# Layer 0's causal mask products in row halves instead of quarters of the array

## Chip, cores and metric

The kernel runs on one core of a Trainium2 chip. The metric is the device time of one execution in microseconds; the kernel before takes 479.67 us (median of three runs, 479.43 to 479.78).

## What is computed

Two transformer layers on x of shape (2, 1024, 128). Only the attention of layer 0 matters here: 16 heads of 8 channels, a causal mask, and a bias that falls linearly with distance.

```python
x = x + attn0(xn) + ffn0(xn)          # xn = layernorm(x)
# attn0, for each batch and head:
att = q @ k.T / sqrt(8) + slope * (s - t for s <= t, -inf for s > t)
att = softmax(att, axis=-1)
y = att @ v                           # then a projection
x = x + attn1(xn) + ffn1(xn)          # layer 1: linear attention, gated experts
```

The softmax needs, for each row of scores, its largest value after the mask. The kernel computes these maxima in a separate pass over the scores and then computes the scores again, transposed, with the maxima subtracted.

## The kernel before

Every engine has its own instruction stream, written out by hand in program order; semaphores tie them together. There is no scheduler: the order on an engine is the order in which the code emits it.

Layer 0's attention runs over 8 groups (2 batches by 4 groups of 4 heads), each in 10 steps, 80 steps in all. A step of TensorE has two halves. In each half it computes the scores of two heads (`scores`, L719) and one "item" beside them, and at the end of the step it multiplies the probabilities of the step before with the values (`pv`, L737). ScalarE takes the exponential of each head's scores (L1517), GpSimd zeroes the upper triangle of the probabilities (L1671). Scores have three banks of PSUM, so the fourth head of a step waits for the exponential of the first.

Most items are maxima items: for a pair of heads and one of nine rounds, `max_piece` (L601) computes untransposed scores of both heads into two banks, one for each head, and VectorE reduces them to row maxima in one instruction (L1189). Two pairs of banks alternate, so an item waits for the reduction of the item before the last. Other items (transposes, the front projections of layer 1, and so on) take turns with them.

In five of the nine rounds one or two of the four 128-column blocks lie on the diagonal and need the causal mask. There `max_done` adds, by products that accumulate into the same banks, a constant matrix of 0 and -1e30 (L615). This gives 80 groups of four products; in 32 groups they have 128 columns, in 48 groups 256.

How a product sits in the array is set by its operands. Scores and maxima products have 55 and 52 rows that start at row 0 or at row 64, and 128 columns of weights: two such products, one in each half of the rows, can run side by side. `pv` has 128 rows and strips of 16 columns. The four mask products of a group have 64 rows and 64 columns each: a quarter of the array, with output rows 0 to 63 or 64 to 127 of the bank (`h`), from the upper or lower half of the rows (`odd`, one for each head).

Masks and identity come with one load (L456) near the start of SyncE's queue. TensorE waits for it once, ahead of its first item.

Of the kernel before, what the change touches and what calls it, by code (L numbers as in the profile page):

```python
# [18 lines left out]
BF16 = mybir.dt.bfloat16  # L19
# [4 lines left out]
P = 128  # L24
# [19 lines left out]
HALF = P // 2  # L44
# [145 lines left out]
def build(nc, x, w, wright, consts, alibi_q, alibi_k, masks, chosen, out):  # L190
    alibi_q, alibi_k, masks, chosen = (v.bitcast(BF16) for v in (alibi_q, alibi_k, masks, chosen))
    with ExitStack() as ctx:
        def sb(name, shape, dt=F32, c=ctx):
            return c.enter_context(nc.sbuf_tensor(name, shape, dt))

        def sem(name):
            return ctx.enter_context(nc.semaphore(name))

        PS = ctx.enter_context(nc.psum_tensor("PS", [P, 8, 512], F32))
# [17 lines left out]
        l0 = ExitStack()  # L217
# [25 lines left out]
        masks_sb = sb("masks_sb", [P, 3, P], BF16, l0)  # L243
        ident_b, causal_b = masks_sb[:, 0, :], masks_sb[:, 1:3, :]
        small = sb("small", [P, 13], F32, l0)
        pick = sb("pick", [P, 2, PAIRS, 4, P], BF16, l0)
        fixed = sb("fixed", [P, T], BF16, l0)
        l0.close()


# [43 lines left out]
        s_masks = sem("s_masks")  # L294
# [152 lines left out]
        def _(sp):  # L447
            xt = x.rearrange("(n p) c -> p n c", p=P)
            for i in range(NSPAN):
# [3 lines left out]
                if i == 1:  # L453
                    sp.dma_start(pick[:, :, :, :].rearrange("p o q a c -> p (o q a c)"), chosen[:, 0:16 * P]).then_inc(s_pick, 16)
                    sp.dma_start(fixed[:, :], chosen[:, 16 * P:]).then_inc(s_pick, 16)
            sp.dma_start(masks_sb[:, :, :], masks).then_inc(s_masks, 16)  # L456
            sp.dma_start(w_sb[:, FRONT:MID], w[:, FRONT:MID]).then_inc(s_mid, 16)
            for b in range(B):
                sp.dma_start(q_scr[b, :, 0:ALIBI_ROWS, :], alibi_q).then_inc(s_scr_fixed, 16)
                for r0, r1, k0 in ((0, ALIBI_ROWS, 0), (MAX_K, EXP_K, ALIBI_ROWS)):  # L460
                    rows = alibi_k[k0:k0 + r1 - r0].rearrange("(o r) t -> o r t", o=1)
# [86 lines left out]
        def _(pe):  # L548
            mm, tr = nc.tensor.matmul, nc.tensor.transpose
# [16 lines left out]
            for i in FIRST:  # L566
                pe.wait_ge(s_xn, TPS * (i + 1))
                for j in range(TPS):
                    last = tr(PS[:, i, P * j:P * j + P], xn[:, TPS * i + j, :], W["ident"])
                last.then_inc(s_xt_ps, 1)  # L570
            pe.wait_ge(s_wq, 2)
            for m in range(NSPAN):
# [2 lines left out]
                mm(PS[:, FRONT_BANK[m], :], W["attn"][:, C * n:C * n + C], xnT[:, SPAN * i:SPAN * i + SPAN],  # L575
                   start=True, stop=True).then_inc(s_qk, 1)
            pe.wait_ge(s_pick, 32)
            pe.wait_ge(s_masks, 16)

            def weights_of(m):  # L580
                return W["k1"][:, P * m:P * m + P] if m < 2 else W["q1"][:, P * (m - 2):P * (m - 2) + P]
# [1 line left out]
            def max_ready(k):  # L583
                _, n, u = ITEMS[k]
                slot = n % OP_SLOTS
                pair, r = MAX_OF[u]
                if n == 0 and r == 0:
                    for w_, it in enumerate(ITEMS):
                        if it[0] == "prep" and it[2] // 2 == pair:
                            used(pe, w_)  # L590
                elif u == 0:
                    pe.wait_ge(s_op[slot], OP_EACH * (n // OP_SLOTS + (slot > 0)))


            def max_piece(k, t, odd):
                _, n, u = ITEMS[k]
                slot, ring = n % OP_SLOTS, 3 + 2 * (k % 2)
                pair, r = MAX_OF[u]
                i, j, nb, at = ROUNDS[r][t]
                rows = rows_of(odd, MAX_K)  # L600
                return mm(PS[:, ring + odd, P * at:P * (at + nb)], q_op[rows, slot, pair, P * i:P * i + P],  # L601
                          k_op[rows, slot, pair, P * j:P * (j + nb)], start=(t == 0), stop=(not OWN[r]),
                          skip_group_check=True)

            def max_done(k, last):
                _, _, u = ITEMS[k]
                ring = 3 + 2 * (k % 2)
                own = OWN[MAX_OF[u][1]]
                if own:
                    cols = slice(own[0], own[-1] + 1, max(1, own[-1] - own[0]))  # L610
                    for h in range(2):
                        for odd in range(2):
                            rows = slice(HALF * odd, HALF * odd + HALF)
                            ps = PS[HALF * h:HALF * h + HALF, ring + odd, :].rearrange("p (b c) -> p b c", c=P)
                            last = mm(ps[:, cols, :], ident_b[rows, rows],  # L615
                                      causal_b[rows, h:h + 1, :].broadcast_to([HALF, len(own), P]),
                                      start=False, stop=True, skip_group_check=True)
                last.then_inc(s_item, 1)


# [1 line left out]
            def scores_beside(s, heads, k):  # L622
                for odd in (1, 0):
                    scores(s, [heads[1 - odd]])
                    if odd:
                        used(pe, k - 2)
                        max_ready(k)
                    for t in range(len(ROUNDS[MAX_OF[ITEMS[k][2]][1]])):
                        last = max_piece(k, t, odd)
                max_done(k, last)  # L630

            def item(k):
# [14 lines left out]
                elif kind == "max":  # L647
                    max_ready(k)
                    for t in range(len(ROUNDS[MAX_OF[u][1]])):
                        for odd in range(2):  # L650
                            last = max_piece(k, t, odd)
                    max_done(k, last)
                elif kind != "turn":
                    o = PS[:, ring:ring + 2, :]
# [1105 lines left out]
def _layer_0_constants():  # L1760
    import numpy as np
    bf = lambda v: (v.astype(np.float32).view(np.uint32) >> 16).astype(np.uint16)
    t = np.arange(T)
    coarse, fine = t // 4 * 4, t % 4
    one = np.ones(T)
    k_rows = np.stack([coarse, fine, one, one, one, one, one])
    q_rows = np.stack([[s * one, s * one, -s * coarse, -s * fine] for s in 0.5 ** np.arange(1, H0 + 1)])
    row = np.arange(P)
    later = np.where(row[None, :] > row[:, None], -1e30, 0.0)
    masks = np.stack([np.eye(P), np.tile(later[:HALF], (2, 1)), np.tile(later[HALF:], (2, 1))], axis=1)  # L1770
    chosen = np.zeros((P, 2, PAIRS, 4, P))
    for h in range(GH):
        pair, at = h // 2, HALF * (h % 2)
        for d in range(D0):
            for j, product in enumerate(PRODUCTS):
                for o in range(2):
                    chosen[D0 * h + d, o, pair, product[o], at + ALIBI_ROWS + D0 * j + d] = 1.0
        for r in range(ALIBI_ROWS):
            chosen[ALIBI_ROWS * h + r, 0, pair, 3, at + r] = 1.0
            chosen[ALIBI_ROWS * GH + r, 1, pair, 3, at + r] = 1.0  # L1780
        for r in range(3):
            chosen[ALIBI_ROWS * (GH + 1) + r, 1, pair, 3, at + MAX_K + r] = 1.0
    fixed = np.zeros((P, T))
    fixed[0:ALIBI_ROWS * GH] = q_rows[0:GH].reshape(-1, T)
    fixed[ALIBI_ROWS * GH:ALIBI_ROWS * (GH + 1) + 3] = k_rows
    return bf(q_rows), bf(k_rows), bf(masks), bf(np.concatenate([chosen.reshape(P, -1), fixed], axis=1))
# [41 lines left out]
```

## Time and profile before

| what | us |
|---|---|
| median of the timed runs | 479.67 |
| the profiled execution: span from its first to its last instruction | 479.1 |
| TensorE busy | 421.0 |
| VectorE busy | 347.2 |
| ScalarE busy | 267.8 |
| GpSimd busy | 191.0 |

The profiled execution has no time of its own beside the span; the timed runs take 0.6 us more than it. The 80 steps of layer 0's attention fill the span from about 45 to 294 us, the last of them beside the start of layer 1, and the mask products lie between 23.7 and 252.4 us. TensorE's busy times overlap, because products in different parts of the array run together and their ends are modelled; so what a product costs is read from the distance between starts.

### The profile page before, as it was taken

The page shows a single profiled execution, that of the slowest core. Times are in us where ns is not written, and L with a number is a line of the kernel's source. Part 1 is how long each engine was busy: PE and PEld are TensorE (multiplying, and loading weights), DVE is VectorE, ACT ScalarE, POOL GpSimd, SP SyncE. Part 2 cuts the span into 40 slices and gives each one's busy share as a digit, 9 for nine tenths or more (in the row PEclk, how much of TensorE's full clock was granted, in tenths as well). Part 3 has the DMA queues.
Part 4 walks back from the last instruction along what each step waited for, and adds up shares of the span by engine and source line. Part 5 has one row for each costly group of instructions (what it writes and reads, how often), then busy time and mean ns, then how long its engine had stood idle before and what let it go on. Part 6 is the DMA issues. An engine that isn't in the chain of part 4 may idle for free.

```text
span 479.1 us, 10844 instructions
## 1 busy us (share of the span) xinstructions
PE 421.0 (88%) x4272; PEld 190.3 (40%) x4272; DVE 347.2 (72%) x595; ACT 267.8 (56%) x596; POOL 191.0 (40%) x281
## 2 busy tenths in 40 slices
PE   2798899889898888988989797998999999989995
PEld 1254222224232332332323233544555546455764
DVE  5767879878889878888795766698954981875540
ACT  2556467876886657776775652456632351354331
POOL 3004342625232220322303119279865665395220
PEclk9999579999999989999999899999999999999999
DMA  8462061431510301103000023022021301220000
GB/s 253 146 193 75 1 199 67 150 89 29 191 38 3 74 2 36 41 2 74 2 2 2 3 78 142 1 100 100 25 90 39 117 28 63 77 79 3 2 24 23
DMA packets 19095, 31.96 MB, mean 67 GB/s; under 512 B 2544, under 2 KB 7120, under 8 KB 18724
## 3 DMA queue, kind: packets, MB, share of 16 engines
q1 hardware_dynamic: 19044, 31.27, 20.2%
q8 instruction: 34, 0.56, 0.5%
q14 instruction: 17, 0.14, 0.1%
HBM read 13.23 MB, written 8.06 MB: 44 GB/s over the span
## 4 chain that ended last, share of the span: by engine, by line
PE 43%; DVE 25%; POOL 12%; issue 6%; ACT 6%; DMA 4%; SPq 2%; DVEq 0%; ACTq 0%; POOLq 0%
DVE pmax L1189 14%; PE PS L737 8%; PE PS L956 6%; POOL qr L1658 5%; PE PS L719 5%; ACT prob L1517 4%; PE PS L601 4%; POOL xn L1710 2%; DMA k_op<-k_scr 2%; PE PS L615 2%; POOL vdec L1693 2%; PE PS L925 2%; PE PS L684 2%; PE PS L852 1%; SPq L494 1%
## 5 line engine op out<-in xcount | busy, mean ns | idle before, releaser
L1517 ACT ACTIVATE prob<-PS 128x512 f32<-128x512 f32 (+1 forms) x320 | 157.8, 560 | 76.1 <-PE PS L719 75.1
L1189 DVE TENSOR_REDUCE pmax<-PS 128x8 f32<-128x1024 f32 x144 | 170.7, 1220 | 39.6 <-PE PS L615 30.6
L1671 POOL TENSOR_SCALAR_AFFINE_SELECT prob<-prob 128x512 f32<-128x512 f32 x64 | 40.0, 637 | 167.9 <-ACT prob L1517 167.9
L719 PE MATMUL PS<-q_op,k_op 55*128 55x512 bf16 (+3 forms) x384 | 95.3, 339 | 7.1 <-ACT prob L1517 4.6
L601 PE MATMUL PS<-k_op,q_op 52*128 52x512 bf16 (+3 forms) x384 | 80.1, 343 | 12.0 <-DVE pmax L1189 8.6
L737 PE MATMUL PS<-prob,vaug 128*16 128x512 f32 (+3 forms) x768 | 80.8, 509 | 2.7 <-POOL prob L1671 1.7
L719 PEld LDWEIGHTS PS<-q_op,k_op 55*128 55x128 bf16 x384 | 26.5, 95 | 86.4 <-ACT prob L1517 65.0
L1710 POOL TENSOR_TENSOR xn<-state,c_sb 128x512 f32<-128x512 f32 x28 | 29.2, 1043 | 43.0 <-DVE state L1383 35.0
L1658 POOL TENSOR_TENSOR qr<-qr,turned 128x512 f32<-128x512 f32 x32 | 42.9, 1364 | 3.4 <-DMA turned<-by_sin 3.4
L1383 DVE TENSOR_TENSOR state<-PS,xn 128x512 f32<-128x512 f32 x28 | 19.2, 685 | 30.3 <-PE PS L938 26.3
L601 PEld LDWEIGHTS PS<-k_op,q_op 52*128 52x128 bf16 x384 | 21.7, 95 | 30.8 <-DVE pmax L1189 22.7
L852 PE MATMUL PS<-xnT,w_sb 128*128 128x512 f32 x60 | 31.7, 627 | 2.1 <-DVE by_sin L1234 2.1
L1545 ACT ACTIVATE vdec<-vk,c_sb 128x64 f32<-128x64 f32 x128 | 32.3, 335 | 0.5
L1584 ACT COPY oT<-PS 128x512 f32<-128x512 f32 x32 | 17.2, 589 | 27.2 <-PE PS L925 27.1
L956 PE MATMUL PS<-oT,w_sb 128*128 128x256 f32 (+1 forms) x160 | 29.2, 341 | 1.2 <-ACT oT L1584 1.2
L1234 DVE TENSOR_TENSOR by_sin<-PS,c_sb 128x512 f32<-128x512 f32 x40 | 27.2, 680 | 2.8 <-DMA turned<-by_sin 2.8
L1230 DVE TENSOR_TENSOR qr<-PS,c_sb 128x512 f32<-128x512 f32 x32 | 21.9, 685 | 8.6 <-PE PS L852 6.0
L956 PEld LDWEIGHTS PS<-oT,w_sb 128*128 128x128 f32 x160 | 25.3, 191 | 6.7 <-issue 3.0
L1534 ACT COPY vk<-PS 128x512 f32<-128x512 f32 x16 | 9.4, 586 | 32.8 <-PE PS L863 32.8
L737 PEld LDWEIGHTS PS<-prob,vaug 128*16 128x16 f32 x768 | 14.6, 96 | 25.8 <-issue 14.8
L1693 POOL TENSOR_TENSOR vdec<-vk,c_sb 128x256 f32<-128x256 f32 x32 | 20.0, 647 | 11.0 <-ACT vk L1534 11.0
L615 PE MATMUL PS<-masks_sb 64*64 64x256 bf16 (+1 forms) x320 | 23.5, 284 | 0.0
(191 smaller groups left out, 540.2 us busy)
## 6 DMA issues: line engine op xcount, KB each, us to landing
turned<-by_sin SPq DMA_DIRECT2D x80, 128.0 KB, 2.0
k_op<-k_scr SPq DMA_DIRECT2D x14, 220.0 KB
q_op<-q_scr SPq DMA_DIRECT2D x14, 208.0 KB
c_sb<-const_dram SPq DMA_DIRECT2D x1, 2060.0 KB, 7.2
w_sb<-w_dram SPq DMA_DIRECT2D x1, 1876.5 KB, 7.7
q_scr<-part_a SPq DMA_DIRECT2D x6, 256.0 KB, 3.3
k_scr<-part_a SPq DMA_DIRECT2D x6, 256.0 KB, 3.6
q_scr<-part_b SPq DMA_DIRECT2D x6, 256.0 KB, 3.5
```

The source lines that it names most:

```text
L601: return mm(PS[:, ring + odd, P * at:P * (at + nb)], q_op[rows, slot, pair, P * i:P * i + P], k_op[rows, slot, pair, P * j:P * (j + nb)], ...
L615: last = mm(ps[:, cols, :], ident_b[rows, rows], causal_b[rows, h:h + 1, :].broadcast_to([HALF, len(own), P]), start=False, stop=True, ski ...
L719: last = mm(PS[:, (GH * s + h) % ST_BANKS, at:at + nn], k_op[rows, slot, h // 2, P * j:P * j + P], q_op[rows, slot, h // 2, P * i0:P * i0 ...
L737: last = mm(PS[STRIP * h:STRIP * h + VW, 7, c0:c0 + nn], vaug[:, TPB * b + j, g * GH + h, :], prob[:, s % P_SLOTS, h, at:at + nn], start=( ...
L852: mm(bank01(("p", i, m)), weights_of(m), xnT[:, SPAN * i:SPAN * i + SPAN], start=True, stop=True).then_inc(s_pj, 1)
L956: last = mm(of_half(ps, s), wo[:, C * kt:C * kt + C], of_half(oT[:, i % 2, kt, :], s), start=False, stop=(chunks.stop == TPS and s == 1 an ...
L1189: vec.tensor_reduce(pmax[:, of_pair, at:at + TPS], both.rearrange("p a (b c) -> p a b c", c=P), AX.X, ALU.max).then_inc(done, 1)
L1517: sca.activation(prob[:, s % P_SLOTS, h, 0:UNIT_W[u]], PS[:, k % ST_BANKS, 0:UNIT_W[u]], ACT.Exp).then_inc(s_exp, 1)
L1545: sca.mul(vdec[:, c % 2, g, h % HPG, :], vk[:, c % 2, D1 * g:D1 * g + D1], K["kdec"][:, h:h + 1]).then_inc(s_vd_a, 1)
L1658: po.tensor_tensor(dst, dst, turned[:, n % TURN_SLOTS, :], ALU.add).then_inc(done, 1)
L1671: po.affine_select(out=blk, in_=blk, compare_op=ALU.is_ge, fill=0.0, base=0, pattern=[[0, GH], [1, P]], channel_multiplier=-1).then_inc(s_ ...
L1710: po.tensor_tensor(faded, state[:, u % STATES, :, :], fade, ALU.mult).then_inc(s_faded, 1)
```

## The change

The mask of a group is still added by four products, but each now has 64 rows and 128 columns of weights. The two of `h = 0` add to all 128 output rows: the mask of rows 0 to 63 of the block through an identity that puts it there, and zero to the others. The two of `h = 1` do so for rows 64 to 127, and only in columns 64 to 127 of each block, since the mask of these rows is zero in the columns before. For half of the products the identity has to send the row half in which they are to the other half of the output; a second matrix, `crossed_b`, the identity rolled by 64 columns, does that. It is a fourth block of the constant array, comes with a load of its own, and lies at the end of layer 0's buffers.

```diff
+        crossed_b = sb("crossed_b", [P, P], BF16, l0)
...
-            sp.dma_start(masks_sb[:, :, :], masks).then_inc(s_masks, 16)
+            sp.dma_start(masks_sb[:, :, :], masks[:, 0:3, :]).then_inc(s_masks, 16)
+            sp.dma_start(crossed_b[:, :], masks[:, 3, :]).then_inc(s_masks, 16)
...
-            pe.wait_ge(s_masks, 16)
+            pe.wait_ge(s_masks, 32)
...
                     for h in range(2):
+                        first = HALF * h
                         for odd in range(2):
                             rows = slice(HALF * odd, HALF * odd + HALF)
-                            ps = PS[HALF * h:HALF * h + HALF, ring + odd, :].rearrange("p (b c) -> p b c", c=P)
-                            last = mm(ps[:, cols, :], ident_b[rows, rows],
-                                      causal_b[rows, h:h + 1, :].broadcast_to([HALF, len(own), P]),
-                                      start=False, stop=True, skip_group_check=True)
+                            ps = PS[:, ring + odd, :].rearrange("p (b c) -> p b c", c=P)
+                            last = mm(ps[:, cols, first:], (ident_b if h == odd else crossed_b)[rows, :],
+                                      causal_b[rows, h:h + 1, first:].broadcast_to([HALF, len(own), P - first]),
+                                      start=False, stop=(h == 1), skip_group_check=True)
...
-    masks = np.stack([np.eye(P), np.tile(later[:HALF], (2, 1)), np.tile(later[HALF:], (2, 1))], axis=1)
+    masks = np.stack([np.eye(P), np.tile(later[:HALF], (2, 1)), np.tile(later[HALF:], (2, 1)), np.roll(np.eye(P), HALF, axis=1)], axis=1)
```

On TensorE, one step of the attention with two masked items stands like this before (step 20; sizes are output rows by columns; L719 is a score, L601 a maxima product, L615 a mask product, L737 probabilities by values):

```order
286 L719 MATMUL PS<-q_op,k_op 128x512
287 L601 MATMUL PS<-k_op,q_op 128x256 x2
288 L719 MATMUL PS<-q_op,k_op 128x512
289 L601 MATMUL PS<-k_op,q_op 128x256 x2
290 L615 MATMUL PS<-masks_sb 64x2x128 x4
291 L719 MATMUL PS<-q_op,k_op 128x512
292 L601 MATMUL PS<-k_op,q_op 128x512
293 L719 MATMUL PS<-q_op,k_op 128x512
294 L601 MATMUL PS<-k_op,q_op 128x512
295 L615 MATMUL PS<-masks_sb 64x128 x4
296 L737 MATMUL PS<-prob,vaug 16x256 x4
```

The first group of masks stands ahead of a score, the second ahead of L737. The same place from the second score's maxima products on, in the changed kernel (L603 is the maxima product, L618 the mask product, L722 the score, L740 probabilities by values):

```order
385 L603 MATMUL PS<-k_op,q_op 128x256 x2
386 L618 MATMUL PS<-masks_sb 128x2x128
387 L618 MATMUL PS<-masks_sb,crossed_b 128x2x128
388 L618 MATMUL PS<-masks_sb,crossed_b 128x2x64
389 L618 MATMUL PS<-masks_sb 128x2x64
390 L722 MATMUL PS<-q_op,k_op 128x512
391 L603 MATMUL PS<-k_op,q_op 128x512
392 L722 MATMUL PS<-q_op,k_op 128x512
393 L603 MATMUL PS<-k_op,q_op 128x512
394 L618 MATMUL PS<-masks_sb 128x128
395 L618 MATMUL PS<-masks_sb,crossed_b 128x128
```

Nothing changes its place. A group still has four products, the first and third in the upper half of the rows, the second and fourth in the lower; they now have all 128 output rows, and the last two half the columns.

On SyncE's queue the loads of the front stand like this in the changed kernel:

```order
7 L457 DMA masks_sb<-masks_dram 128x384
8 L458 DMA crossed_b<-masks_dram 128x128
9 L459 DMA w_sb<-w_dram 128x260
10 L461 DMA q_scr<-alibi_q_dram 16x4096
11 L464 DMA k_scr<-alibi_k_dram 16x4096
```

The second row is new; all that follows on the queue is issued one place later.

## Rows read from the trace of the kernel before

**Rows 1.** The chain of waits over the whole span, its sum by line.
```profile
by line: DVE pmax L1189 14.2%; PE PS L737 7.6%; issue 6.3%; PE PS L956 6.0%; POOL qr L1658 5.4%; PE PS L719 5.2%; ACT prob L1517 3.6%; PE PS L601 3.5%; POOL xn L1710 2.3%; DMA k_op<-k_scr 2.3%; PE PS L615 1.9%; POOL vdec L1693 1.7%; PE PS L
```

**Rows 2.** The chain's pieces (start us, us, what): first and last mask group.
```profile
23.77 0.18 PE PS L615 x4
...
244.64 0.26 PE PS L615 x4
```

**Rows 3.** The chain's pieces in one step.
```profile
219.86 0.33 PE PS L719
...
220.28 0.61 ACT prob L1517
...
220.93 0.39 PE PS L719
```

**Rows 4.** Who waited for L615 (us, times).
```profile
  DVE pmax L1189: 30.6, 38
```

**Rows 5.** TensorE in order of time (start us, us, what): columns within the halves.
```profile
103.79 0.39 PE L601 MATMUL PS<-k_op,q_op 52*128 52x512 bf16 x1
103.96 0.22 PE L719 MATMUL PS<-q_op,k_op 55*128 55x128 bf16 x1
104.01 0.38 PE L601 MATMUL PS<-k_op,q_op 52*128 52x512 bf16 x1
104.02 0.59 PE L719 MATMUL PS<-q_op,k_op 55*128 55x384 bf16 x4
```

**Rows 6.** TensorE in order of time: with masks ahead of L737, and without.
```profile
99.86 0.39 PE L601 MATMUL PS<-k_op,q_op 52*128 52x512 bf16 x1
100.18 0.25 PE L615 MATMUL PS<-masks_sb 64*64 64x128 bf16 x4
100.36 1.05 PE L737 MATMUL PS<-prob,vaug 128*16 128x512 f32 x8
...
102.48 0.39 PE L601 MATMUL PS<-k_op,q_op 52*128 52x512 bf16 x1
102.80 1.05 PE L737 MATMUL PS<-prob,vaug 128*16 128x512 f32 x8
```

**Rows 7.** TensorE in order of time: masks ahead of a score.
```profile
108.15 0.25 PE L615 MATMUL PS<-masks_sb 64*64 64x128 bf16 x4
108.33 0.28 PE L719 MATMUL PS<-q_op,k_op 55*128 55x256 bf16 x1
...
110.52 0.30 PE L615 MATMUL PS<-masks_sb 64*64 64x256 bf16 x4
110.76 0.39 PE L719 MATMUL PS<-q_op,k_op 55*128 55x512 bf16 x1
```

**Rows 8.** Weight loads by line and form: count, busy us, mean ns, idle before.
```profile
L601 PEld LDWEIGHTS PS<-k_op,q_op 52*128 52x128 bf16 x384 | 21.7, 95 | 30.8 <-DVE pmax L1189 22.7 <-issue 4.8
L615 PEld LDWEIGHTS PS<-masks_sb 64*64 64x64 bf16 x320 | 9.2, 105 | 22.2 <-issue 22.2
```

**Rows 9.** All engines in order of time: from the masks to VectorE.
```profile
204.92 0.30 PE L615 MATMUL PS<-masks_sb 64*64 64x256 bf16 x4
...
205.28 1.23 DVE L1189 TENSOR_REDUCE pmax<-PS 128x8 f32<-128x1024 f32 x1 [0.42 <-PE PS L615]
...
209.11 0.25 PE L615 MATMUL PS<-masks_sb 64*64 64x128 bf16 x4
...
209.41 1.22 DVE L1189 TENSOR_REDUCE pmax<-PS 128x8 f32<-128x1024 f32 x1 [0.42 <-PE PS L615]
```

**Rows 10.** The mask load by its line: ns to issue, start us, us to landing.
```profile
L456 SPq DMA_DIRECT2D masks_sb<-masks_dram x1: 643/643/643, 4.4 to 4.4; - x1
...
DMA to landing us min/median/max: 6.8/6.8/6.8
```

**Rows 11.** Busy time in two stretches: engines, then TensorE's granted clock, DMA share, GB/s.
```profile
46.00:49.50 3.50, 1.58 (x9) 0.43 (x10) 3.50 (x4) 1.88 (x4) 0.20 (x1) 1.00 0.28 62
49.50:66.50 17.00, 15.54 (x109) 4.32 (x105) 12.70 (x13) 7.05 (x15) 7.39 (x17) 0.50 0.13 41
```

## The prediction

> **What bounds the kernel now.** I read the chain of waits first, since the engines' busy shares mix two layers. Its sum by line [rows 1] gives the products that add the causal mask (L615) 1.9% of a span of 479.1 us, so about 9.1 us, beside 14.2% for VectorE's maxima (L1189) and a few per cent each for scores (L719), maxima products (L601) and probabilities by values (L737). Gone through piece by piece, the chain passes through 39 of the 80 groups of four mask products, from 23.8 to 244.6 us (the first and the last in [rows 2]). What takes over behind these 39 sets what the change is worth: 16 times VectorE, which waited for the masks (7 groups of 128 columns, 9 of 256); 17 times L737 (3 and 14); 4 times a front pass in another division of the array (2 and 2); 2 times a score (both 128).
>
> In the other steps the chain runs as in [rows 3]: first score, 0.61 us of exponential on ScalarE, then the last score of the same step, which had to wait for it. Masks in the first half of such a step lie inside that wait; only those of its second half lie on the path.
>
> VectorE stood idle 30.6 us in 38 waits ended by L615 [rows 4], 0.8 us each: there is room to start it earlier. I then read one stretch of TensorE in order of time, start to start, to get the price of a group.
>
> **The change part by part.**
>
> *Streaming.* In a half of the rows 512 columns take 0.23 us from one start to the next with other weights (103.79 to 104.02), 128 columns 0.05 (103.96 to 104.01) [rows 5]. So about 0.11 for 256, 0.055 for 128.
>
> *Price of a group before.* Going in: the last maxima product starts at 99.86, the masks at 100.18; less 0.22 of streaming, 0.10 us in which nothing streams. Coming out: 0.18 us from the masks' start to L737 for 128 columns, of which 0.055 is streaming [rows 6]. Before a score it is the same, 0.18 for 128 and 0.24 for 256 [rows 7]. The four start together, so all four cost one product's streaming. A group takes 0.28 us for 128 columns and 0.34 for 256. A pass from the halves straight to L737 without masks also loses 0.10 (102.48 to 102.80 is 0.32, less 0.22) [rows 6].
>
> *Price after.* Score, maxima and mask are then all 64 rows by 128 columns: the gap going in goes, the one coming out stays only where another division follows. In each half two products follow one another, one of full width and one of half width: 0.055 + 0.03 and 0.02 for two changes of weights, 0.10 us; for 256 columns 0.11 + 0.055 + 0.015 = 0.18. No row of before shows four such groups of weights in a row, so both ends: nothing added by weights (0.085 and 0.165), or each load in the open (the loads' own 95 ns [rows 8], the slower rival below). I take the low side, since the 0.05 for 128 columns already contains a change of weights.
>
> *Weights.* Loads of 64 rows by 128 columns (L601) last 95 ns, those of the quarters 105 ns [rows 8]. The Trainium skill, "TensorE: Matmul & The Clock Gate", section "LDWEIGHTS (loading the stationary operand)", lets a load take as long as its columns need at 1.2 GHz; by it the new loads would be twice as long as the old, an estimate of 107 against 53 ns. The trace does not agree: the wider load is the shorter one.
>
> *What a group saves.* Followed by a score: 0.28 - 0.10 = 0.18 (128) and 0.34 - 0.18 = 0.16 (256). Followed by another division, 0.10 of coming out is paid: 0.08 and 0.06. Towards VectorE: before, masks' start to the reduction 0.30 (209.11 to 209.41) and 0.36 (204.92 to 205.28) [rows 9], with 0.095 of going in 0.395 and 0.455. After, the second product starts 0.055 or 0.11 later, takes 0.19 (an estimate: the 0.22 of 128 columns in [rows 5] less 64 columns) or 0.22, and the 0.06 to 0.07 between the product's end and VectorE in [rows 9] stay: 0.305 and 0.40. It saves 0.09 and 0.05.
>
> *Sum on the chain.* VectorE: 7 x 0.09 + 9 x 0.05 = 1.08. L737: 3 x 0.08 + 14 x 0.06 = 1.08. Front passes: 2 x 0.08 + 2 x 0.06 = 0.28. Scores: 2 x 0.18 = 0.36. Together 2.8 us. This is an upper end for this chain, because a path just behind it takes over where the gain is larger than its lead. L737 itself is not held: it uses the step before's probabilities. Late next are the two reductions of a step on VectorE (1.23 us each in [rows 9]) and the exponential of [rows 3]. The lower end is 0, another chain level everywhere; the mean idle time of 0.8 us before VectorE against 0.05 to 0.09 of gain puts it near the upper one. I take seven tenths, 2.0 us.
>
> *The loads.* The mask load keeps three of four blocks, and a second one of 32 KB (128 rows of 256 bytes) is issued behind it. An issue takes 0.64 us on SyncE and the landing 6.8 us, from 4.4 to about 11.2 us [rows 10]. With one issue more it is some 12 us, and all behind it on that queue (weights of the middle, fixed rows of the scratch) moves 0.6 us. TensorE waits for both ahead of its first item, and its first mask products are on the chain at 23.8 us [rows 2], so this is hidden; without that cover it would be 0.6 us. The smaller mask buffer in layer 0's memory costs no instruction.
>
> Against the profiled execution: 479.1 - 2.0 = 477.1 us of span. The timed runs have a median of 479.67, 0.6 us more than the span; with that the forecast is 477.7 us.
>
> **The rivals.**
>
> *Every freed slice of TensorE counts.* 30 of the 80 groups stand ahead of a score or maxima product (14 of 128, 16 of 256), 50 ahead of something else (18 and 32): 14 x 0.18 + 16 x 0.16 + 18 x 0.08 + 32 x 0.06 = 8.4 us, 471.2. For it: TensorE has more busy time than any other engine. Against: the chain of [rows 3], in which the last score waits for ScalarE whatever is freed ahead of it.
>
> *Another chain takes it.* VectorE's series of reductions is level with the chain nearly everywhere, and about 0.5 us comes through: 479.2. For it: stretches in which the chain is reductions alone, 14.2% of it [rows 1]. Against: the waits of [rows 4].
>
> *The clock.* TensorE got half its clock (1.2 of 2.4 GHz) from 49.5 to 66.5 us, behind a stretch in which it was busy 1.58 of 3.50 us while VectorE was busy throughout [rows 11]. With shorter mask groups TensorE is idle a little more; if the half clock lasts a fifth longer, 3.4 us, half of that is lost: 477.7 + 1.7 = 479.4. It could as well end so much sooner: 476.0.
>
> *Weights in the open (slower).* If the second product of a half gets its weights only when the first has streamed, and the first only when the maxima product has, two loads of 0.095 [rows 8] stand in each half's path: 0.28 and 0.355 us a group. Ahead of L737 and front passes that is 0.10 and 0.12 lost, ahead of VectorE 0.10 and 0.135: 7 x 0.10 + 9 x 0.135 + 5 x 0.10 + 16 x 0.12 = 4.3, 484.0 us. It decides from the point where the second product starts over 0.15 us behind the first. Against: 103.96 to 104.01.
>
> *The gaps stay (slower).* If they come from something else than the division (the accumulation, the short column ranges), only the longer streaming is left: 0.03 for 14 groups, 0.055 for 25: 1.8 us, 481.5. The Trainium skill, "TensorEngine Tiling (Array Packing)", section "Theoretical Speedup", counts only how many tiles work side by side; by that alone four quarters beat two halves and this rival would be the forecast. The trace agrees that the quarters run together, but shows 0.20 us of gaps around them.
>
> **How the numbers follow.** Forecast 0.61 (own range 476.8 to 478.7), all of TensorE 0.05, another chain 0.12, the clock 0.11, weights 0.06, gaps 0.05. A measurement tells 0.2% (1.0 us) from no change. Faster: 0.61 + 0.05 + 0.02 of the clock's good side = 0.68. Slower: 0.11. Same: 0.21. The range for 8 in 10 leaves out the largest gain and both slower cases and takes in the clock on both sides: 475.9 to 479.6.
>
> **What would show it.** Right: mask products of 64 by 128 that start with no gap behind the maxima products, the second of a half 0.05 to 0.12 us behind the first; a group ahead of a score takes 0.10 or 0.18; L737 starts 0.06 to 0.08 earlier after the last maxima product; less idle time of VectorE behind the masks, more idle time of scores behind ScalarE. Wrong: a gap of 0.1 still ahead of the masks, a second product over 0.15 behind the first, half clock beyond 66.5 us, or a TensorE share of the chain that falls while VectorE's rises by as much.

## The result and the profile after

The changed kernel takes 477.17 us (median of 20 runs, 475.05 to 480.5) and the kernel before 480.26 us (20 runs, 478.9 to 483.62): a ratio of 0.9935, 95% interval 0.9918 to 0.9952, so 2.3 to 3.9 us faster. The forecast was 2.0 us faster. One run of the kernel before, of 485.99 us, fell into a slower state of the chip and is left out of all that follows. The profiled execution of the changed kernel has a span of 474.5 us within a time of 476.29 us.

The price of a group of masks can be read where the forecast read it. TensorE of the changed kernel in order of time (start us, us, what; L603 maxima product, L618 mask product, L722 score, L740 probabilities by values), a group of 128 columns ahead of L740:

```profile
98.17 0.39 PE L603 MATMUL PS<-k_op,q_op 52*128 52x512 bf16 x1
98.39 0.22 PE L618 MATMUL PS<-masks_sb,crossed_b 64*128 64x128 bf16 x1
98.39 0.24 PE L618 MATMUL PS<-masks_sb 64*128 64x128 bf16 x2
98.45 0.19 PE L618 MATMUL PS<-masks_sb,crossed_b 64*128 64x64 bf16 x1
98.57 0.62 PE L740 MATMUL PS<-prob,vaug 128*16 128x512 f32 x4
```

The masks start 0.22 us behind the 512 columns of the maxima product, where before it was 0.32 [rows 6]: nothing is lost going in. The second product of a half starts 0.06 behind the first. L740 starts 0.40 us behind the maxima product, 0.50 before: 0.10 saved.

With 256 columns ahead of L740, the most frequent group on the chain, first the changed kernel and then the kernel before:

```profile
95.56 0.39 PE L603 MATMUL PS<-k_op,q_op 52*128 52x384 bf16 x2
...
96.05 0.62 PE L740 MATMUL PS<-prob,vaug 128*16 128x512 f32 x4
```
```profile
97.19 0.39 PE L601 MATMUL PS<-k_op,q_op 52*128 52x384 bf16 x2
...
97.74 1.04 PE L737 MATMUL PS<-prob,vaug 128*16 128x512 f32 x7
```

From the maxima products to the probabilities by values this is 0.49 us in place of 0.55: 0.06 saved.

Ahead of a score, first 256 columns:

```profile
108.66 0.27 PE L603 MATMUL PS<-k_op,q_op 52*128 52x256 bf16 x1
108.76 0.27 PE L618 MATMUL PS<-masks_sb 64*128 64x256 bf16 x1
108.77 0.32 PE L618 MATMUL PS<-masks_sb,crossed_b 64*128 64x256 bf16 x2
108.88 0.21 PE L618 MATMUL PS<-masks_sb 64*128 64x128 bf16 x1
108.93 0.38 PE L722 MATMUL PS<-q_op,k_op 55*128 55x512 bf16 x1
```

The group takes 0.17 us from its start to the score, in place of 0.24 [rows 7], and nothing stands ahead of it. With 128 columns ahead of a score, and with VectorE's reduction (L1192) behind it, all engines:

```profile
205.85 0.22 PE L618 MATMUL PS<-masks_sb 64*128 64x128 bf16 x1
...
205.91 0.19 PE L618 MATMUL PS<-masks_sb 64*128 64x64 bf16 x1
...
205.94 0.38 PE L722 MATMUL PS<-q_op,k_op 55*128 55x512 bf16 x1
...
206.14 1.23 DVE L1192 TENSOR_REDUCE pmax<-PS 128x8 f32<-128x1024 f32 x1 [0.31 <-PE PS L618]
```

0.09 us to the score in place of 0.18 [rows 7], and 0.29 to the reduction; before it was 0.30 [rows 9], but with 0.10 of going in ahead of it. For 256 columns:

```profile
201.63 0.27 PE L603 MATMUL PS<-k_op,q_op 52*128 52x256 bf16 x1
...
201.74 0.27 PE L618 MATMUL PS<-masks_sb 64*128 64x256 bf16 x1
...
201.86 0.21 PE L618 MATMUL PS<-masks_sb 64*128 64x128 bf16 x1
...
202.11 1.22 DVE L1192 TENSOR_REDUCE pmax<-PS 128x8 f32<-128x1024 f32 x1 [0.36 <-PE PS L618]
```

From the start of the last maxima product to the reduction this is 0.48 us. The same place of the kernel before, in the trace that [rows 9] is from (its masks start at 204.92, its reduction at 205.28):

```profile
204.72 0.27 PE L601 MATMUL PS<-k_op,q_op 52*128 52x256 bf16 x1
```

That makes 0.56, so 0.08 saved.

The chain of waits, its sum by line, and what waited for the masks, in the changed kernel:

```profile
DVE pmax L1192 13%; PE PS L740 7%; PE PS L959 6%; POOL qr L1661 6%; PE PS L722 5%; ACT prob L1520 5%; PE PS L603 3%; DMA k_op<-k_scr 2%; POOL xn L1713 2%; SPq L496 2%; POOL vdec L1696 2%; PE PS L928 2%; PE PS L687 2%; PE PS L855 2%; PE PS L618 1%
```
```profile
  DVE pmax L1192: 28.0, 39
```

Read piece by piece, the masks are 6.6 us of the chain in 44 pieces, 1.4% of the span (the line above has whole per cents), against 9.3 us in 39, or 1.9% [rows 1]. VectorE still waited for them 39 times, 2.6 us less in all [rows 4]. Weight loads of the new form are no longer than those of the old (columns as in [rows 8]):

```profile
L618 PEld LDWEIGHTS PS<-masks_sb 64*128 64x128 bf16 x160 | 14.8, 98 | 3.5 <-issue 0.2
L618 PEld LDWEIGHTS PS<-masks_sb,crossed_b 64*128 64x128 bf16 x160 | 13.9, 99 | 4.1 <-issue 0.8
```

The idle time ahead of these loads fell from 22.2 us [rows 8] to 7.6. One group of each kernel shows why, the changed one first:

```profile
201.63 0.10 PEld L618 LDWEIGHTS PS<-masks_sb,crossed_b 64*128 64x128 bf16 x1
```
```profile
204.92 0.11 PEld L615 LDWEIGHTS PS<-masks_sb 64*64 64x64 bf16 x4 [0.21 <-issue]
```

In halves the first mask weights are loaded while the maxima products stream, 0.11 us ahead of the first mask product (201.74). In quarters all loads start only with the masks, at 204.92. So the 0.10 us going in can be the array emptying, or the loads that are not fetched ahead into quarters; both go with the change of division, and no run here separates them.

TensorE's time at half clock, however, differs between the two profiled executions. Busy time of the changed kernel in three stretches (columns as in [rows 11]):

```profile
44.80:48.00 3.20, 1.63 (x14) 0.34 (x10) 3.05 (x3) 1.58 (x3) 0.00 (x0) 0.95 0.49 113
48.00:58.00 10.00, 8.53 (x57) 3.27 (x56) 8.93 (x9) 4.00 (x7) 2.77 (x7) 0.50 0.01 2
58.00:80.00 22.00, 18.05 (x179) 6.26 (x180) 17.39 (x17) 16.92 (x36) 8.19 (x14) 1.00 0.44 145
```

Half clock lasted some 10 us here, 17 in the profile before [rows 11]. So part of the 4.6 us between the two spans is clock, and the first question for the experiments is how much of the 3.1 us is.

### The profile page after: what moved, and what is told of

Read it like the earlier page. It is cut to its first block, busy times and chain, and to the rows that moved or that the text cites. A ratio compares the mean times of both kernels' runs of the same rounds, so it can differ in the third digit from the quotient of the medians.

```text
span 474.5 us, 10844 instructions
## 1 busy us (share of the span) xinstructions
PE 409.8 (86%) x4271; PEld 195.4 (41%) x4272; DVE 347.4 (73%) x595; ACT 267.6 (56%) x596; POOL 191.2 (40%) x281
## 3 DMA queue, kind: packets, MB, share of 16 engines
q1 hardware_dynamic: 19188, 31.30, 20.5%
## 4 chain that ended last, share of the span: by engine, by line
PE 42%; DVE 24%; POOL 12%; ACT 7%; issue 7%; DMA 5%; SPq 2%; DVEq 0%; ACTq 0%; POOLq 0%
DVE pmax L1192 13%; PE PS L740 7%; PE PS L959 6%; POOL qr L1661 6%; PE PS L722 5%; ACT prob L1520 5%; PE PS L603 3%; DMA k_op<-k_scr 2%; POOL xn L1713 2%; SPq L496 2%; POOL vdec L1696 2%; PE PS L928 2%; PE PS L687 2%; PE PS L855 2%; PE PS L618 1%
## 5 line engine op out<-in xcount | busy, mean ns | idle before, releaser
L1192 DVE TENSOR_REDUCE pmax<-PS 128x8 f32<-128x1024 f32 x144 | 170.5, 1221 | 36.5 <-PE PS L618 28.0
L722 PE MATMUL PS<-q_op,k_op 55*128 55x512 bf16 (+3 forms) x384 | 93.2, 333 | 9.6 <-ACT prob L1520 5.2
L603 PE MATMUL PS<-k_op,q_op 52*128 52x512 bf16 (+3 forms) x384 | 80.1, 337 | 13.9 <-DVE pmax L1192 9.6
L740 PE MATMUL PS<-prob,vaug 128*16 128x512 f32 (+3 forms) x768 | 78.9, 498 | 2.8 <-POOL prob L1674 2.8
L722 PEld LDWEIGHTS PS<-q_op,k_op 55*128 55x128 bf16 x384 | 26.6, 95 | 88.1 <-ACT prob L1520 67.6
L1386 DVE TENSOR_TENSOR state<-PS,xn 128x512 f32<-128x512 f32 x28 | 19.2, 686 | 30.2 <-PE PS L941 26.3
L603 PEld LDWEIGHTS PS<-k_op,q_op 52*128 52x128 bf16 x384 | 21.8, 94 | 33.2 <-DVE pmax L1192 24.3
L618 PE MATMUL PS<-masks_sb 64*128 64x128 bf16 (+2 forms) x160 | 27.3, 234 | 0.0
L618 PE MATMUL PS<-masks_sb,crossed_b 64*128 64x128 bf16 (+2 forms) x160 | 25.3, 234 | 0.0
L740 PEld LDWEIGHTS PS<-prob,vaug 128*16 128x16 f32 x768 | 14.5, 95 | 25.3 <-issue 15.2
```

The source lines that it names most:

```text
L618: last = mm(ps[:, cols, first:], (ident_b if h == odd else crossed_b)[rows, :], causal_b[rows, h:h + 1, first:].broadcast_to([HALF, len(ow ...
L722: last = mm(PS[:, (GH * s + h) % ST_BANKS, at:at + nn], k_op[rows, slot, h // 2, P * j:P * j + P], q_op[rows, slot, h // 2, P * i0:P * i0 ...
L740: last = mm(PS[STRIP * h:STRIP * h + VW, 7, c0:c0 + nn], vaug[:, TPB * b + j, g * GH + h, :], prob[:, s % P_SLOTS, h, at:at + nn], start=( ...
L1192: vec.tensor_reduce(pmax[:, of_pair, at:at + TPS], both.rearrange("p a (b c) -> p a b c", c=P), AX.X, ALU.max).then_inc(done, 1)
```

## The experiments

Theory A is that of the forecast: a change of the array's division costs a gap, the change takes it away, and what counts is which groups lie on the chain. The rivals: B, the gain is clock; C, it is the fewer columns; D, another chain is level. Each run lists its span and its mean granted clock. From these comes the time at half clock, (1 - clock) x 2 x span. Over the 220 runs that list a clock a line with one slope for all and a level for each kernel has a slope of 0.23 us (standard error 0.02) for each us at half clock. "At equal half clock" below is the distance between these levels, with its standard error. The line takes a microsecond at half clock to cost the same wherever it lies. The filled kernels below show that it does not, so the last column is an estimate, and a rough one for the kernels whose time at half clock is far from that of before: halves over all columns, no masks, and the filled ones.

| kernel | runs | mean us | mean us at half clock | to before | to before at equal half clock |
|---|---|---|---|---|---|
| before | 83 | 480.07 | 21.2 | | |
| changed | 29 | 477.05 | 20.6 | -3.0 | -2.9 +- 0.2 |
| quarters, short second pair | 12 | 480.30 | 19.7 | +0.2 | +0.6 +- 0.3 |
| halves, all columns | 12 | 477.50 | 14.1 | -2.6 | -1.0 +- 0.3 |
| no masks | 12 | 478.01 | 33.5 | -2.1 | -4.9 +- 0.4 |
| only groups ahead of a score | 12 | 479.85 | 23.0 | -0.2 | -0.7 +- 0.3 |
| only the other groups | 6 | 476.83 | 17.6 | -3.2 | -2.4 +- 0.4 |
| items early | 12 | 477.87 | 23.8 | -2.2 | -2.8 +- 0.3 |
| masked items early | 12 | 478.74 | 26.3 | -1.3 | -2.5 +- 0.3 |
| changed, idle time filled | 6 | 476.96 | 14.4 | -3.1 | -1.6 +- 0.4 |
| changed, filled for longer | 12 | 478.17 | 8.1 | -1.9 | +1.1 +- 0.4 |
| before, idle time filled | 12 | 480.27 | 15.3 | +0.2 | +1.6 +- 0.3 |

### The changed kernel again

No edit.

> The changed kernel once more, for its clock and its time beside the kernel before on one chip. Theory A (the gaps around a group of quarters are gone, 0.05 to 0.18 us a group, 2 to 3 us in all, whatever the clock): 0.4 to 0.7% faster than before, and runs at the same mean granted clock differ by 1.5 us or more. Rival B (most of the gain is a shorter stretch at half clock): the runs of the changed kernel differ among themselves by as much as the gain, their time follows the mean granted clock, and at equal clock less than 1 us is left.

476.56 us against 480.29, ratio 0.9926 (0.9899 to 0.9952). The runs of the changed kernel do spread by 2.5 us here and by 5.4 in the first set, but at half clock before and changed spend the same, 21.2 and 20.6 us, and at equal half clock 2.9 us are left. Side by side on the chip of this run it was 21.3 and 17.7 us: of the 3.8 us between the means, 0.8 would be clock, and 2.9 are left again. B falls.

### Quarters with a short second pair

```diff
-                            last = mm(ps[:, cols, :], ident_b[rows, rows],
-                                      causal_b[rows, h:h + 1, :].broadcast_to([HALF, len(own), P]),
+                            last = mm(ps[:, cols, first:], ident_b[rows, rows],
+                                      causal_b[rows, h:h + 1, first:].broadcast_to([HALF, len(own), P - first]),
```

(in the kernel before, with `first = HALF * h`.)

> The kernel before, with the second pair of quarter products only over columns 64 to 127 of each block, where its mask is not zero. Theory A (it is the division of the array): the four quarters run together, so the pair of full width still sets the time; the gaps of 0.10 us going in and 0.13 us coming out stay, and the time is that of before within 0.2%. Rival C (it is the quarter fewer columns): 0.3% faster or more, most of what the change brought.

481.05 us, ratio 1.0005 (0.9976 to 1.0035): no gain. A quarter of the columns less, in the old division, brings nothing. C, the columns by themselves, falls.

### Halves over all columns

```diff
-                        first = HALF * h
+                        first = 0
```

> The changed kernel with both products of a half over all columns of their blocks. Theory A: no gaps ahead of the masks, as in the changed kernel, but the second product streams 64 or 128 columns more, 0.03 or 0.055 us a group: a group takes 0.115 or 0.22 us ahead of a score and 0.21 or 0.32 ahead of probabilities by values; some 40 groups on the chain give back 1 to 2 us of the gain, so 0.1 to 0.4% faster than before. Rival C (columns): no faster than before.

477.26 us, ratio 0.9947 (0.9923 to 0.9971): 2.6 us faster on average, more than the 0.5 to 1.9 us that were expected. But it had less time at half clock than any kernel without filled idle time, 14.1 us; at equal half clock it is 1.0 us faster than before, within what was expected, and 1.9 behind the changed kernel. Its group of 256 columns ahead of a score, TensorE in order of time:

```profile
109.16 0.27 PE L618 MATMUL PS<-masks_sb 64*128 64x256 bf16 x1
109.17 0.38 PE L618 MATMUL PS<-masks_sb,crossed_b 64*128 64x256 bf16 x2
109.28 0.27 PE L618 MATMUL PS<-masks_sb 64*128 64x256 bf16 x1
109.39 0.38 PE L722 MATMUL PS<-q_op,k_op 55*128 55x512 bf16 x1
```

0.23 us in place of 0.17. So the division alone is faster than quarters. The half width of the second pair, worth nothing in quarters, saves 0.06 us in this group: in halves the second product waits behind the first, in quarters it runs beside it. How much of the whole gain that makes is not settled: 0.4 us by the mean times, 1.9 at equal half clock. From the first to the last of VectorE's 144 reductions, single profiled executions take 226.4 us here, 226.3 and 225.5 in the changed kernel (the run again is the second) and 229.2 before.

### No masks

```diff
-                if own:
+                if False:
```

> The kernel before without the mask products of layer 0's maxima (the maxima are then taken over later positions too): how much the whole of them is worth. Theory A: the 39 groups on the chain of before cost 0.18 to 0.28 us each there, 8 us; with what takes over behind them 5 to 8 us faster than before, 2 to 5 us faster than the changed kernel. Rival D (VectorE or ScalarE is right behind): no more than 1 us faster than the changed kernel.

477.96 us, ratio 0.9973 (0.9952 to 0.9995): less gained than by the change, as D would have it, and not the 5 to 8 us of A. But TensorE spent 33.5 us at half clock on average. In the profile the first stretch lasts 20.5 us in place of 17 [rows 11], and others follow (columns as in [rows 11]):

```profile
46.10:66.60 20.50, 17.02 (x94) 4.49 (x93) 16.46 (x16) 10.01 (x20) 8.07 (x17) 0.50 0.18 54
107.50:111.00 3.50, 3.50 (x34) 1.23 (x26) 3.13 (x4) 2.02 (x6) 1.69 (x3) 0.51 0.00 0
169.00:176.00 7.00, 6.90 (x38) 2.77 (x36) 3.95 (x6) 2.78 (x7) 1.22 (x2) 0.51 0.01 2
```

At equal half clock it is 4.9 us faster than before and 2.0 faster than the changed kernel, about the low end of what A expected (5 to 8, and 2 to 5). By this estimate the masks cost 4.9 us on the path before and 2.0 now, and taking all of them away loses 2.8 us (12.3 us more at half clock by 0.23) to the clock.

A stretch at full clock in each of these profiled executions bears the estimate out. From the 101st of VectorE's 144 reductions to the last it is 68.5 us without masks (181.2 to 249.7), 69.9 before (183.3 to 253.2), and 69.7 and 69.2 in the two profiles of the changed kernel. That is 1.4 us for 23 of the 80 groups, and 0.7 to 1.2 us against the changed kernel, which is hard to square with D's limit of 1 us for all 80. At this rate all the masks of before would cost 4.9 us, an estimate from single executions.

### Only the groups ahead of a score, and only the others

```diff
+                            if (k in AHEAD_OF_SCORE) != True:      # other kernel: != False
+                                ps = PS[HALF * h:HALF * h + HALF, ring + odd, :].rearrange("p (b c) -> p b c", c=P)
+                                last = mm(ps[:, cols, :], ident_b[rows, rows],
+                                          causal_b[rows, h:h + 1, :].broadcast_to([HALF, len(own), P]),
+                                          start=False, stop=True, skip_group_check=True)
+                                continue
```

> The changed kernel, but only the 30 groups of masks that stand ahead of a score or a maxima product are in halves; the other 50 are in quarters as before. Each of the 30 frees 0.16 to 0.18 us of TensorE, in all 5.1 of the 8.4 us of all groups. Theory A (what counts is which groups lie on the chain of waits): of the 2.8 us, the 2 groups ahead of a score (0.36 us) and the 9 of the 16 ahead of VectorE that stand before a score (5 x 0.09 + 4 x 0.05), so about 1.0 us faster than before at the same time at half clock. Rival (TensorE's free time counts wherever it is): 60% of the gain, 1.8 us or more.

> The other way about: the 50 groups ahead of something else are in halves, the 30 ahead of a score or a maxima product in quarters. Theory A: the 17 groups ahead of probabilities by values, the 4 ahead of a front pass and 7 of those ahead of VectorE, about 1.8 us faster than before at the same time at half clock. Rival: 40% of the gain, 1.2 us or less.

The 30 groups ahead of a score: 479.94 us, ratio 0.9991 (0.9972 to 1.0011), 0.7 us faster at equal half clock (1.0 expected by A). The other 50: 476.85 us, ratio 0.9928 (0.9903 to 0.9953), 2.4 us faster (1.8 expected). The two add up to 3.1, the change as a whole to 2.9. By the forecast's prices the 30 groups free 5.1 of the 8.4 us of TensorE; they bring about a quarter of the gain: freed time counts where the chain passes, not wherever it is.

### Items ahead of the last score

```diff
+                late = heads[0] == GH // 2
                 for odd in (1, 0):
-                    scores(s, [heads[1 - odd]])
+                    if odd or not late:
+                        scores(s, [heads[1 - odd]])
...
                 max_done(k, last)
+                if late:
+                    scores(s, [heads[1]])
```

In the second kernel `late` asks for masks as well (`and len(OWN[...]) > 0`).

> The changed kernel with the item of a step's second half ahead of the step's last score, which waits for ScalarE in half of the steps. Theory A: the masks of these items then lie inside that wait, 0.09 or 0.17 us a group on the path ahead of probabilities by values, 1 to 2.5 us faster than the changed kernel, unless the last score is late where VectorE is behind. Rival D (the maxima's reductions are level): the last score then waits behind the item's wait for VectorE, and it is no faster or slower than the changed kernel.

> As the kernel with every such item early, but only for the items that have masks; the others stay beside the last score. Theory A: the same gain, 1 to 2.5 us over the changed kernel, since the others gained nothing by the move. Rival D: no faster than the changed kernel.

477.66 us (0.9962, 0.9939 to 0.9984) and 478.4 us (0.9976, 0.9952 to 0.9999): no faster than the changed kernel. By the means they are 0.8 and 1.7 us slower, at equal half clock 0.1 and 0.4, within the error. A's forecast for these two missed. What can be seen in the first of them is one step with a masked item, TensorE in order of time (L726 is the score, L744 probabilities by values):

```profile
77.56 0.40 PE L603 MATMUL PS<-k_op,q_op 52*128 52x384 bf16 x4
77.79 0.27 PE L618 MATMUL PS<-masks_sb,crossed_b 64*128 64x256 bf16 x1
...
78.04 0.39 PE L726 MATMUL PS<-q_op,k_op 55*128 55x384 bf16 x2
78.36 1.05 PE L744 MATMUL PS<-prob,vaug 128*16 128x512 f32 x8
```

The last score starts with no wait ahead of it, at 78.04, so the item, now without a score beside it in the other half, has used up the wait that it was put into. Rival D has little part in it: between 60 and 253 us the weight loads of scores waited 47.0 us for the exponential, in place of 57.3 in the changed kernel, and those of maxima products 19.2 us for VectorE, in place of 18.1. That the lost overlap takes up the gain in all steps is argued from the one step.

### Idle time filled

```diff
+                    for _ in range(2 if 17 <= k < 22 else 0):
+                        max_piece(k, 0, odd)
                     for t in range(len(ROUNDS[MAX_OF[ITEMS[k][2]][1]])):
                         last = max_piece(k, t, odd)
```

(the same in `item`; `17 <= k < 27` in the longer one; and the first on the kernel before.)

> The changed kernel with idle time of TensorE filled ahead of the stretch at half clock: in the five items of step 0 (44 to 49 us), where TensorE waits 0.5 to 1 us an item for VectorE, the first maxima product of each bank is written twice more ahead of the real one. If the half clock behind it comes from TensorE standing idle there, most of the stretch of 10 us goes: the mean granted clock rises by 0.01 to 0.02 and, at 0.23 us for each us at half clock, the kernel is 2 to 4 us faster than the changed one. Rival: the half clock comes from elsewhere; the clock stays, and the time is that of the changed kernel or up to 0.5 us more.

> The same with the ten items of steps 0 and 1 filled, up to about 55 us. If idle time further on keeps the clock at half, this kernel has less half clock than the one with five; the products of step 1 stand on the path more often, so at the same time at half clock it loses up to 2 us. Rival: as the one with five, or slower, with the clock unchanged.

> The kernel before with the same five items filled. If the clock and the change are two separate things, it gains what the changed kernel gains by the filling, 2 to 4 us, and stays 2.8 us behind it at the same time at half clock. Rival: the change's gain is itself clock, and with both filled the two kernels are within 1 us.

476.68 us (0.9939, 0.9916 to 0.9962), 478.4 us (0.9958, 0.9938 to 0.9979) and, on the kernel before, 480.63 us (1.0001, 0.9976 to 1.0027). The filling does what was expected of the clock: time at half clock falls from 20.6 to 14.4 and 8.1 us, and from 21.2 to 15.3. It brings no time, where 2 to 4 us were expected. By the line above, the filled kernels would be 1.3 and 4.0 us slower than the changed one at equal half clock, and 1.6 slower than the one before, but the profiled executions show no such cost of the filling. VectorE's reductions of the longer filling and of the changed kernel (count, ns, first and last start):

```profile
L1197 DVE TENSOR_REDUCE pmax<-PS x144: 1210/1223/1228, 24.1 to 249.6; 128x8 f32<-128x1024 f32 x144
```
```profile
L1192 DVE TENSOR_REDUCE pmax<-PS x144: 1214/1224/1229, 23.6 to 249.9; 128x8 f32<-128x1024 f32 x144
```

From the first to the last this is 225.5 us with the longer filling and 225.3 with the shorter one, against 226.3 and 225.5 in the two profiles of the changed kernel. The longer filling had no half clock at all in that time, the changed kernel 10 us from 48 to 58 us and 3.4 us near 172. So the half clock that the filling took away had cost little there, or the filling costs as much as it gave back. What made this execution of the longer filling slower lies behind the reductions: 227.4 us to the end of the span in place of 224.6, with two short stretches at half clock that the changed kernel's execution does not have (columns as in [rows 11]):

```profile
265.50:273.00 7.50, 6.51 (x32) 1.80 (x24) 3.20 (x12) 4.51 (x9) 0.00 (x0) 0.77 0.01 2
289.00:297.00 8.00, 5.42 (x36) 3.84 (x32) 4.20 (x13) 0.58 (x1) 8.00 (x8) 0.79 0.36 133
```

So the price of half clock depends on where it lies. Filled, the two kernels are 3.3 us apart (3.1 at equal half clock): the gain of the change is not clock. Their reductions take 228.9 us before and 225.3 changed, with 10 us at half clock among them in both. None of these kernels is clearly faster than the changed one.

## Why the prediction came out as it did

**Gaps and streaming: right.** Going in costs nothing in halves, the gap coming out stays ahead of another division, and a group takes 0.09 and 0.17 us ahead of a score (0.10 and 0.18 forecast). The rivals "gaps stay" and "weights in the open" fall with the rows above. The Trainium skill, "TensorEngine Tiling (Array Packing)", section "Key Properties", says that a change of the division empties TensorE while a change of the tile within one does not; the times of this case agree, with 0.10 us on entering quarters and none on entering mask products in halves.

**Weights: right side chosen.** Two changes of weights add about 0.005 us to a group, not 0.02. The rule of the Trainium skill for the length of a load by its columns ("TensorE: Matmul & The Clock Gate", section "LDWEIGHTS (loading the stationary operand)"), which the prediction set aside, does not agree with these traces on the shorter loads: by it 64 columns would take half as long as 128, but loads of 128 columns last 98 and 99 ns in the rows above, and those of 64 columns lasted 105 [rows 8].

**The term towards VectorE: too small.** 0.09 and 0.05 us a group were forecast, 0.10 and 0.08 measured. The estimate of how long the last product needs until VectorE starts was too long: from the 128 columns of the second product to the reduction it was to be 0.29 us, and it is 0.25 (201.86 to 202.11). L737 with 128 columns saved 0.10, not 0.08. With the measured sizes the chain sums to 7 x 0.10 + 9 x 0.08 + 3 x 0.10 + 14 x 0.06 + 2 x 0.10 + 2 x 0.06 + 2 x 0.18 = 3.2 us, not 2.8.

**The share that comes through: the step that missed.** "I take seven tenths" was the one number that no row gave. At equal half clock 2.9 +- 0.2 us came, about nine tenths of 3.2. Paths behind the chain do take over in places, as this stretch of the changed kernel's chain shows. A load of operands has stepped in there; the chain of before runs through such loads at two other places, but at this one through steps like that of [rows 3]:

```profile
214.86 0.39 PE PS L603 x2
...
216.36 5.64 DMA k_op<-k_scr
```

but of the sum only some 0.3 us did not arrive. The wait of 0.8 us per group in [rows 4] spoke for a share near one; it was quoted and then not followed.

**The loads: hidden.** The second load was issued at 5.4 us and landed 5.7 us later, at 11.1, and the first mask product of the changed kernel starts at 23.3 us.

**The sum's frame: 0.6 us was wrong.** The profiled execution of the changed kernel has 1.8 us around its span, and 83 runs of the kernel before average 480.07 us, not 479.67. The forecast of the difference does not depend on it, the forecast time does by 0.4 to 0.6 us. That the forecast time of 477.7 us lies only 0.5 us from the measured 477.17 is in part luck: the gain was forecast 1.1 us too small, and the time that it was taken from was 0.6 us too low.

**The rivals.** "Every freed slice counts" falls with the two partial kernels. "Another chain takes it" (0.5 us) falls by the size that came through. "The clock" happened in single runs, in both directions, and evens out: the two kernels differ by 0.6 us at half clock, worth 0.1 us.

## What to carry to other kernels

Small products that stand between others are cheapest in the division of their neighbours, even where another division would run more of them side by side: here the switch cost 0.2 us a group, and one product behind another 0.03 to 0.06. Price such a change on the groups that lie on the chain, by what stands behind each, and where idle time of the waiting engine is far longer than the gain, do not discount the sum without a row that says so: here, with 0.8 us of idle time against some 0.1 us of gain, about nine tenths of it arrived. Before comparing two kernels by single profiles, look at how long each was at half clock, and where.

## What the runs showed of the hardware

Leaving work out can cost clock. Without the masks TensorE was 33.5 us at half clock in place of 21.2, and with more streamed columns in each group of halves 14.1 in place of 20.6 (17.7 on the same chip); fewer columns in quarters, on the other hand, left it at 19.7. So the masks seemed to be worth 2.1 us and were worth more, 4.9 by the two estimates above.

What a microsecond at half clock cost depended on where it lay. Over all runs it was 0.23 us on average. With the quarters of short second pairs, a stretch of 3.4 us at half clock (226 to 232 us) went with 1.7 us more from the 101st reduction to the last, 71.6 us in place of 69.9 before, or 0.5 for each. Between 48 and 58 us, where VectorE was busy for most of the time, no cost can be seen: from the first reduction to the 61st it was 93.2 and 92.8 us in the changed kernel with 10 us at half clock, and 93.0 without any in the longer filling, whose products may have a cost of their own. One slope for a whole kernel is therefore no more than a first correction.
